# Three x buffers instead of four, statistics one pair ahead, and the fold's averages taken column by column

## What was changed

x gets three buffers in place of four, so the loads of x are issued three pairs ahead in place of four, in both passes, and one pair of x in place of two is loaded at the start of the first pass's block. VectorE no longer runs the group statistics two pairs and the channel statistics three pairs ahead: a step begins with both for p+1, then the leaky step and moments of p. TensorE's averaging matmul and ScalarE's signs of p+1 move from before chunk 1 to before chunk 2. At the end of the first pass x of pair 0 is loaded last, and pair 2 at the start of the second. In the fold, sums that were taken for both halves of the channels at once are taken for one half after the other.

```diff
-NXB = 4
+NXB = 3
...
-        vv = sb("vv", [128, 2, pairs, 2])
+        vv = sb("vv", [128, 8, pairs])
...
-                for u in range(2):
-                    sp.wait_ge(x_in[u], NX)
-                    load_x(sp, 2 + u, x_in[u])
+                sp.wait_ge(x_in[0], NX)
+                load_x(sp, 2, x_in[0])
                 kept.load_constants(sp)
                 with sp.Fori(0, pairs // 2 - 2) as i:
                     for u in range(2):
                         step(2 * i + u, u)
                         settle(sp)
                         sp.wait_ge(used_ok, 2 * i + u + 1)
-                        load_x(sp, 2 * i + u + 4, x_in[u])
+                        load_x(sp, 2 * i + u + 3, x_in[1 - u])
+                step(pairs - 4, 0)
+                sp.wait_ge(used_ok, pairs - 3)
+                load_x(sp, pairs - 1, x_in[1])
                 for u in range(2):
                     sp.wait_ge(l1_out[u], 16)
                     sp.dma_start(lin[:, u, :], l1_d[u, :, :]).then_inc(l1_in[u], 16)
-                for p in range(4):
-                    step(pairs - 4 + p, p % 2)
-                    sp.wait_ge(used_ok, pairs - 3 + p)
-                    wait(sp, x_in2[p % 2], NX * (p // 2))
-                    load_x(sp, p, x_in2[p % 2])
+                step(pairs - 3, 1)
+                sp.wait_ge(used_ok, pairs - 2)
+                load_x(sp, 1, x_in2[1])
+                step(pairs - 2, 0)
+                step(pairs - 1, 1)
+                sp.wait_ge(used_ok, pairs)
+                load_x(sp, 0, x_in2[0])
...
-                def step(p, i, u, groups, stats):
+                def step(p, i, u, last):
+                    if not last:
+                        channel_stats(p + 1, i + u, 1 - u)
+                        group_stats(p + 1, 1 - u)
                     leaky(p, u)
                     moments(p, u)
-                    if groups:
-                        group_stats(p + 2, u)
-                    if stats:
-                        channel_stats(p + 3, i + 1 + u, 1 - u)
...
                 kept.make_shifts(dve)
-                channel_stats(1, 0, 1)
-                group_stats(1, 1)
-                channel_stats(2, 1, 0)
-                with dve.Fori(0, pairs // 2 - 2) as i:
+                with dve.Fori(0, pairs // 2 - 1) as i:
                     for u in range(2):
-                        step(2 * i + u, i, u, True, True)
-                step(pairs - 4, pairs // 2 - 2, 0, True, True)
-                step(pairs - 3, pairs // 2 - 2, 1, True, False)
-                step(pairs - 2, pairs // 2 - 1, 0, False, False)
-                step(pairs - 1, pairs // 2 - 1, 1, False, False)
+                        step(2 * i + u, i, u, False)
+                step(pairs - 2, pairs // 2 - 1, 0, False)
+                step(pairs - 1, pairs // 2 - 1, 1, True)
...
                     for c in range(NCH):
-                        if c == 1 and not last:
+                        if c == 2 and not last:
                             signs(p + 1, i + u, 1 - u)
                         evacuate(act, u, c, conv_ok, NCH * p + c + 1, evac_ok)
...
                     for c in range(NCH):
-                        if c == 1 and not last:
+                        if c == 2 and not last:
                             groups(p + 1)
                         wait(pe, evac_ok, NCH * (p - 1) + c + 1)
                         conv_chunk(pe, 0, u, c, conv_ok)
...
-        ML, EL, MA, MB, EA, EB, ELA = range(7)
+        ML, EL, MA, EA, ELA, MB, EB = range(7)
...
-                cm, ce = st_c[:, :, :, 0], st_c[:, :, :, 1]
-                gm, gr = st_g[:, :, 0, :], st_g[:, :, 2, :]
-                v0, v1 = vv[:, 0, :, :], vv[:, 1, :, :]
-                tt(v0, cm, gm, ALU.subtract)
...
-                for at, v in ((MA, v0), (EA, v1)):
-                    then(dve.tensor_reduce(sc[:, at:at + 2], v.rearrange("p q t -> p t q"), AX.X, ALU.add))
-                ts(sc[:, MA:MA + 4], sc[:, MA:MA + 4], 1.0 / pairs, None, ALU.mult)
...
+                for t, mean, square in ((0, MA, EA), (1, MB, EB)):
+                    cm, ce = st_c[:, :, t, 0], st_c[:, :, t, 1]
+                    gm, gr = st_g[:, :, 0, t], st_g[:, :, 2, t]
+                    tt(vv[:, 0, :], cm, gm, ALU.subtract)
...
+                    then(dve.tensor_reduce(c(mean), vv[:, 0, :], AX.X, ALU.add))
+                    then(dve.tensor_reduce(c(square), vv[:, 1, :], AX.X, ALU.add))
+                    ts(c(mean), c(mean), 1.0 / pairs, None, ALU.mult)
+                    ts(c(square), c(square), 1.0 / pairs, None, ALU.mult)
...
-                pe.wait_ge(fold, 4 + 8 + 3 + 3)
+                pe.wait_ge(fold, 4 + 2 * 12 + 3)
...
+                sp.wait_ge(x_in2[0], NX)
+                load_x(sp, 2, x_in2[0])
                 store_x3(0, 0)
                 with sp.Fori(0, pairs // 2 - 2) as i:
                     for u in range(2):
                         load_l1(2 * i + u + 2, u)
                         settle(sp)
                         sp.wait_ge(x3_out[u], NX * i + NX)
-                        load_x(sp, 2 * i + u + 4, x_in2[u])
+                        load_x(sp, 2 * i + u + 3, x_in2[1 - u])
                         step(2 * i + u, u, False)
```

More of the change, by code:

```diff
@@ L494, in _ @@
                 tt(c(EL), c(EL), mv[:, 0, 1:2], ALU.add)
-                cm, ce = st_c[:, :, :, 0], st_c[:, :, :, 1]
-                gm, gr = st_g[:, :, 0, :], st_g[:, :, 2, :]
-                v0, v1 = vv[:, 0, :, :], vv[:, 1, :, :]
-                tt(v0, cm, gm, ALU.subtract)
[L499 to L505, removed]
-                for at, v in ((MA, v0), (EA, v1)):
-                    then(dve.tensor_reduce(sc[:, at:at + 2], v.rearrange("p q t -> p t q"), AX.X, ALU.add))
-                ts(sc[:, MA:MA + 4], sc[:, MA:MA + 4], 1.0 / pairs, None, ALU.mult)
-                tt(v0[:, :, 0], st_x[:, :], st_g[:, :, 2, 0], ALU.mult)
-                then(dve.tensor_reduce(c(ELA), v0[:, :, 0], AX.X, ALU.add))
+                for t, mean, square in ((0, MA, EA), (1, MB, EB)):
+                    cm, ce = st_c[:, :, t, 0], st_c[:, :, t, 1]
+                    gm, gr = st_g[:, :, 0, t], st_g[:, :, 2, t]
+                    tt(vv[:, 0, :], cm, gm, ALU.subtract)
+                    tt(vv[:, 0, :], vv[:, 0, :], gr, ALU.mult)
+                    ts(vv[:, 1, :], cm, -2.0, None, ALU.mult)
+                    tt(vv[:, 1, :], vv[:, 1, :], gm, ALU.add)
+                    tt(vv[:, 1, :], vv[:, 1, :], gm, ALU.mult)
+                    tt(vv[:, 1, :], vv[:, 1, :], ce, ALU.add)
+                    tt(vv[:, 1, :], vv[:, 1, :], gr, ALU.mult)
+                    tt(vv[:, 1, :], vv[:, 1, :], gr, ALU.mult)
+                    then(dve.tensor_reduce(c(mean), vv[:, 0, :], AX.X, ALU.add))
+                    then(dve.tensor_reduce(c(square), vv[:, 1, :], AX.X, ALU.add))
+                    ts(c(mean), c(mean), 1.0 / pairs, None, ALU.mult)
+                    ts(c(square), c(square), 1.0 / pairs, None, ALU.mult)
+                tt(vv[:, 2, :], st_x[:, :], st_g[:, :, 2, 0], ALU.mult)
+                then(dve.tensor_reduce(c(ELA), vv[:, 2, :], AX.X, ALU.add))
                 ts(c(ELA), c(ELA), 1.0 / (pairs * HALF), None, ALU.mult)
@@ L540, in _ @@
                     ts(aff[:, :, 2 * t], gr, c(scale), None, ALU.mult)
-                    tt(v0[:, :, t], aff[:, :, 2 * t], gm, ALU.mult)
-                    ts(aff[:, :, 2 * t + 1], v0[:, :, t], -1.0, c(shift), ALU.mult, ALU.add)
+                    tt(vv[:, 0, :], aff[:, :, 2 * t], gm, ALU.mult)
+                    ts(aff[:, :, 2 * t + 1], vv[:, 0, :], -1.0, c(shift), ALU.mult, ALU.add)
             @block.tensor
             def _(pe):
-                pe.wait_ge(fold, 4 + 8 + 3 + 3)
+                pe.wait_ge(fold, 4 + 2 * 12 + 3)
                 pe.matmul(ps[:, 0:7], avg[:, 1, :], sc[:, 0:7], start=True, stop=True).then_inc(avg_ok, 1)
@@ L601, in _ @@
                         sp.wait_ge(x3_out[u], NX * i + NX)
-                        load_x(sp, 2 * i + u + 4, x_in2[u])
+                        load_x(sp, 2 * i + u + 3, x_in2[1 - u])
                         step(2 * i + u, u, False)
-                for u in range(2):
-                    load_l1(pairs - 2 + u, u)
-                    step(pairs - 4 + u, u, False)
+                load_l1(pairs - 2, 0)
+                sp.wait_ge(x3_out[0], NX * (pairs // 2 - 1))
+                load_x(sp, pairs - 1, x_in2[1])
+                step(pairs - 4, 0, False)
+                load_l1(pairs - 1, 1)
+                step(pairs - 3, 1, False)
                 step(pairs - 2, 0, False)
```

## What the kernel has to compute

```python
def _L0_conv_ref(x, w1, w2, g1, b1, g2, b2, g3, b3):
    x = channel_shuffle(x, 2)
    xa, xb = jnp.split(x, 2, axis=1)
    x1 = bin_active(x)                       # sign
    x1 = gconv3x3(x1, w1, stride=1, groups=2)
    x1 = leaky_relu(x1)
    x2 = batchnorm_train(x1, g1, b1)         # statistics over the batch
    x3 = jnp.concatenate((x2 + xa, xb), axis=1)
    x3 = batchnorm_train(x3, g2, b2)
    x3 = channel_shuffle(x3, 2)
    x4 = bin_active(x3)
    x4 = gconv3x3(x4, w2, stride=1, groups=2)
    x4 = leaky_relu(x4)
    x4 = batchnorm_train(x4, g3, b3)
    x5a, x5b = jnp.split(x3, 2, axis=1)
    return jnp.concatenate((x4 + x5a, x5b), axis=1)

x = x + _L0_conv_ref(_gn(x), ...)            # _gn: group norm with 32 groups
x = x + _L1_conv_ref(_gn(x), ...)            # deformable convolution, untouched
```

## The kernel as it stood

| what | value |
| --- | --- |
| median of 3 runs | 2951.02 us |
| the profiled execution's own time | 2954.09 us |
| its span | 2952.3 us |
| TensorE busy (PE) | 2707.7 us, 92% |
| VectorE busy (DVE) | 2190.7 us, 74% |
| ScalarE busy (ACT) | 2106.7 us, 71% |
| mean granted TensorE clock | 0.971 of full speed |
| DMA, mean over the span | 189 GB/s |
| first pass, 100 to 340 us | TensorE busy 240.00 us of 240, DMA share 0.53 |
| second pass, 382 to 660 us | TensorE busy 277.60 us of 278, DMA share 0.90 |

### Its profile

One profiled execution on the slowest core, in us unless ns is written; L12 is line 12 of the kernel. 1 busy time (PEld: TensorE's weight loads), 2 busy tenths in 40 slices (PEclk: granted clock), 3 DMA queues, 4 the chain that ended last, 5 costly groups with the idle time before them and its releaser, 6 DMA issues. The chain is left out here.

```text
span 2952.3 us, 99348 instructions
## 1 busy us (share of the span) xinstructions
PE 2707.7 (92%) x40456; PEld 2151.1 (73%) x40456; DVE 2190.7 (74%) x3095; ACT 2106.7 (71%) x4273; POOL 1925.4 (65%) x1451
## 2 busy tenths in 40 slices
PE   3999789993899999999999999999999999999998
PEld 2666456772677778787778777777878787777886
DVE  3555423334989898988889797989798888989763
ACT  2444256653887878787878787787878787878782
POOL 1000000003888988888888888888988888888892
PEclk8999889996899999999999999999999999999999
DMA  4555579974677777777777786777777777777675
GB/s 106 129 127 151 131 203 265 266 192 155 163 188 198 204 202 196 191 214 194 206 194 205 186 216 186 197 204 191 208 192 214 187 205 191 205 192 213 170 182 153
DMA packets 343610, 559.00 MB, mean 189 GB/s; under 512 B 159184, under 2 KB 245712, under 8 KB 342992
## 3 DMA queue, kind: packets, MB, share of 16 engines
q1 hardware_dynamic: 284112, 461.96, 62.0%
q10 hardware_dynamic: 59136, 91.76, 8.8%
HBM read 351.36 MB, written 202.19 MB: 187 GB/s over the span
## 5 line engine op out<-in xcount | busy, mean ns | idle before, releaser
L1273 PE MATMUL acc_p<-abuf,vbd 128*32 128x170 f32 (+9 forms) x20480 | 1033.8, 371 | 10.4 <-issue 9.6
L1273 PEld LDWEIGHTS acc_p<-abuf,vbd 128*32 128x32 f32 (+1 forms) x20480 | 805.1, 144 | 230.6 <-issue 24.9
L1106 ACT ACTIVATE dwt<-xp,wts 128x224 f32<-128x224 f32 x2016 | 803.3, 487 | 41.0 <-ACT wst L1130 32.3
L977 DVE TENSOR_TENSOR pr<-mh_p,ht 128x864 f32<-128x864 f32 x672 | 668.9, 1051 | 23.2
L1250 PE MATMUL win_p<-pr,smat 128*128 128x160 f32 x4032 | 617.0, 308 | 13.2 <-POOL pr L1063 12.2
L243 PE MATMUL cv<-cin,wb 128*64 128x392 bf16 x6912 | 590.1, 333 | 26.0 <-ACT cin L222 26.0
L1250 PEld LDWEIGHTS win_p<-pr,smat 128*128 128x128 f32 x4032 | 562.6, 192 | 39.1 <-issue 13.7
L243 PEld LDWEIGHTS cv<-cin,wb 128*64 128x64 bf16 x6912 | 401.7, 110 | 208.3 <-ACT cin L222 26.1
L1046 POOL TENSOR_TENSOR dwt<-dwt 128x896 f32<-128x896 f32 x224 | 519.1, 2317 | 4.7 <-ACT dwt L1106 4.7
L1060 POOL TENSOR_TENSOR pr<-pr 128x576 f32<-128x576 f32 x224 | 316.6, 1413 | 211.4 <-DVE pr L977 211.4
L967 DVE TENSOR_TENSOR mh_p<-oms,ht 128x864 f32<-128x864 f32 x224 | 392.3, 1752 | 7.1 <-ACT ht L1121 7.1
(11 more groups left out here) (131 smaller groups left out, 2579.7 us busy)
## 6 DMA issues: line engine op xcount, KB each, us to landing
abuf<-weight_scratch SPq DMA_DIRECT2D x784, 240.0 KB, 4.1
weight_scratch<-wst ACTq DMA_DIRECT2D x112, 800.0 KB, 5.1
xt<-x SPq DMA_DIRECT2D x128, 392.0 KB, 7.5
rows_scratch<-vsb SPq DMA_DIRECT2D x224, 128.0 KB, 3.2
vbd<-rows_scratch SPq DMA_DIRECT2D x896, 32.0 KB, 4.5
x_scratch<-xt SPq DMA_DIRECT2D x64, 392.0 KB, 6.7
y<-x SPq DMA_DIRECT2D x64, 392.0 KB, 5.4
x3h<-x_scratch SPq DMA_DIRECT2D x64, 392.0 KB, 5.7
```

What stands on the lines that cost most here:

```text
L977: dve.tensor_tensor(pr[:, j % 2, slots, :, :, :].rearrange("p k e x z -> p e k (x z)"), mh[:, a, :, :].rearrange("p (k x) z -> p k (x z)", ...
L1106: ins = act.activation(dwt[:, j % 2, k, :].rearrange("p (r w) -> p r w", w=W), image[:, r:r + BR, k % 3:k % 3 + W], ACT.Identity, scale=dw ...
L1273: mm = pe.matmul(acc_p[32 * (2 * s + b):32 * (2 * s + b) + 32, 0:2 * TN].rearrange("p (k w) -> p k w", w=W)[:, k0:k1 + 1, x0:x1], vbd[0:K, ...
```

## Forecast, written ahead of the run

The prediction took TensorE to bound both convolution passes. It summed +32 us of waits, -12.5 us at the start and +2.7 us in the fold to +22 us on 2951.0, so 2973 us, with 8 in 10 between 2962 and 2982.

## Measured

The edit cost 1.6% of the run time.

| | before | after |
| --- | --- | --- |
| median | 2952.56 us (2949.64 to 2955.40, 4 runs) | 2999.44 us (2996.04 to 3000.77, 4 runs) |
| ratio | | 1.0157, 95% interval 1.0140 to 1.0175 |
| the profiled execution's own time | 2954.09 us | 2998.01 us |
| its span | 2952.3 us | 2996.1 us |

The change makes the kernel 46.9 us slower. The direction was forecast, the size was not: 2973 us, with a range to 2982 us.

The account below looks back on a forecast made before the run.

Parts of the forecast that it names:

- the missing buffer: Convolution passes: the missing fourth buffer matters little, as loads are issued about two pairs before use and land in 7.5 us.
- TensorE would wait for the statistics ahead of chunk 2: First pass: the averaging matmul waits for VectorE's statistics in each of 14 pairs, +32 us in all.
- the signs off the critical path: First pass: ScalarE's signs, 6.45 us, end near 180.8, ahead of the next pair at about 183, and add nothing.
- The size of the wait: First pass: statistics end near 173.5, chunks 0 and 1 about 171.3, so TensorE waits 2.2 to 2.3 us per pair.
- Its two durations: VectorE, first pass: leaky step at 162.75 to end of moments at 168.69, then statistics lasting 4.8 us.
- The granted clock: First pass: a clock falling at the new stalls was the range's high side, with no term in the sum.
- The start: First pass's start: earlier constants, matmul 8 us sooner, one more chunk within the wait, 4.6 us; together -12.5 us.
- The fold: Fold between the passes: 13 more chained VectorE instructions at about 0.2 us each, +2.7 us.
- The second pass unchanged: Second pass: keeps its period, as loads are issued at the same place; its first x lands beneath the fold.

## Afterwards

### Why the prediction was right in its direction and wrong in its size

The main cause of the loss is that VectorE now takes a pair's statistics of x one pair later, after the leaky step and moments of the pair before, so that TensorE stands still in the middle of each of 14 pairs until they are ready. With the order of before the change TensorE never idled there, and a pair took 18.6 us; with the new order it takes 21.3 or 23.3 us. The new order and the later averaging matmul, put into the kernel before with its four buffers and its loads kept, took 3005.3 us, against 2952.8 us for the kernel before in the same series of runs, and their 14 pairs 311.46 us against 311.42 us after the change. So the missing buffer is no part of the loss in those pairs.

- That TensorE would wait for the statistics ahead of chunk 2 in each of 14 pairs, with the signs off the critical path: right. From 60 to 380 us the profile shows 14 waits, all for the last instruction of the statistics, and none for ScalarE's signs.
- The size of the wait, 2.2 to 2.3 us: too small. The forecast let the statistics begin at the very end of the moments. Its two durations came out: 5.9 us from the leaky step to the end of the moments (5.96 us measured) and 4.8 us of statistics (4.78 us). Between them VectorE stood idle for 0.31 us inside its loop and 0.69 us at the loop's turn, which the sum put at nothing, and the waits were 2.60 and 2.97 us in turn, 2.76 us in the mean. With VectorE's loop written out and nothing else changed they were 2.11 us. Before the change this time was hidden in about 6.8 us of idle time that VectorE had in every pair. This term was mis-sized by about 7 us: 38.6 us of waits against 32.
- The granted clock: the step that failed most. The forecast named a clock falling at the new stalls as its high side, gave it nothing in the sum, and let the range end 9 us above the sum. It fell behind 7 of the 14 waits, to the lower of its levels (1.2 GHz; the stretches so disturbed show 0.84 in place of 1.00), and a pair's matmuls then took 20.0 us in place of 18.34: 11.6 us. With most of the idle time filled by needless matmuls the granted clock was 1.00 from 70 to 380 us and the kernel fell from 2999.4 to 2985.1 us, the 14 pairs by 11.5 us. The Trainium skill, in "TensorE: Matmul & The Clock Gate", section "HAM oscillation — how this bites in real kernels", describes a loop whose waits bring the clock down again and again, so that the price is paid per turn. The trace agrees in kind, behind 7 of 14 waits; they are for VectorE here, and for DMA in the loop that the section describes.
- The start, -12.5 us: nearly right, -11.2 us. The constants were usable 7.3 us sooner, with one pair of x ahead of them in place of two; the averaging matmul of pair 1 ran 6.9 us sooner, where 8 us had been forecast, and one more chunk ran during the wait. With the later place of the matmul and signs as the only change the first leaky step came 3.4 us sooner and the kernel took 2948.8 us, a ratio of 0.9984 to before.
- The fold, thirteen more chained VectorE instructions at about 0.2 us each, +2.7 us: right, 2.69 us.
- The second pass unchanged: right for the period, 18.16 us a pair in both. The pass took 1.04 us more, all of it in its first chunk (7.48 us against 6.44 us from TensorE's first matmul to ScalarE's copy), a chunk that ran partly at the lower clock in both (granted clock 0.62 and 0.73). That is not the buffers either: with four of them and only the place of the matmul and signs changed, this chunk took 7.06 us. The loads, three pairs ahead, were never waited for.

The sum as measured in the profiled executions: 38.6 us of waits, 11.6 us of slow clock and about 1 us of small gaps in the 14 pairs, -11.2 us at the start, +2.7 us in the fold and +1.2 us behind it, 43.8 us. The forecast had +32, -12.5 and +2.7. So of the 21.6 us that it fell short in these executions, 11.6 us are the clock and 6.6 us the waits. What stays open is why the clock falls behind one wait and not behind the next: a wait of 2.59 us was followed by a slow pair and one of 2.97 us by a full-speed one, so the length of the wait doesn't decide alone. With four buffers and the new order it was again 7 of 14, and 4 of those 7 stood behind the shorter waits of 2.6 us.

### What to carry to other kernels

When a change moves work of a second engine onto the path of the engine that bounds the stage, the wait must be sized with that engine's loop work, which was hidden until then: here 0.5 to 0.9 us per pair beside 2.1 us. Where new idle time appears inside a stretch in which TensorE was never idle, put a term for the granted clock into the sum and not only into the tail: here it added 30% to the waits. A statistic that the next tile needs belongs a whole tile ahead on an engine that has the room; with it a tile ahead, the place at which TensorE picks it up cost nothing.

### What the runs showed of the hardware

- Needless matmuls made the kernel faster: with 15 times 2.15 us of them it took 14.4 us less, 11.5 us of it in the 14 pairs, where the granted clock stayed at 1.00. The Trainium skill, in "TensorE: Matmul & The Clock Gate", section "What's actually happening", says that the throttled state is the default and activity releases it. This run agrees, with 1.00 against 0.96 from 70 to 380 us.
- In one profiled execution each, waits of 2.1 us, with no other difference in TensorE's work, brought the clock down 2 times in 14; waits of 2.5 to 3.1 us 7 times in 14; waits of 0.5 to 1.1 us behind 2.15 us of needless matmuls never.
- A loop turn of VectorE cost 0.38 us (0.69 against 0.31 us of idle time) on top of the loop's work in each step, which was 0.49 us. The Trainium skill, in "Advanced Engine Details and Errata", section "Control Flow Timing", has about 51 ns for a plain branch and about 108 ns for a compare and branch. One of each would be 0.16 us, an estimate by that page and less than half of what the trace shows for the turn.
